# Mixture of experts: the down weights' high and low halves side by side in one tile

## The chip, the cores and the metric

One core of a Trainium2 chip runs the whole program in one launch. The metric is the device time of an execution in microseconds. The kernel before was run three times: 5881.00, 5883.54 and 5884.43 us, median 5883.54 us.

## The reference

Three layers follow each other on x of shape (16, 1024, 256): a mixture of experts, attention, and the same mixture of experts again. The change touches the mixture alone, and so acts twice:

```
x = x + 0.5 * ffn(layernorm(x))
x = x + attention(layernorm(x))
x = x + 0.5 * ffn(layernorm(x))

ffn: router_logits = x @ router_w + router_b      # 8 experts, the top 2 of each token
     activated = silu(tokens @ we_gate[e]) * (tokens @ we_up[e])     # 256 -> 256
     ff_out = (activated @ we_down[e]) * weight   # added over a token's two experts
```

## The kernel before

16384 tokens with two experts each make 32768 rows, which the kernel sorts by expert into blocks of 128 rows. The first mixture (tiles named m1...) has 264 blocks, the second (m2...) 288. Every block belongs to one expert, whose number is loaded into a register on TensorE (line 391), so that the addresses of the weights are made at run time.

Float32 products come from single-pass float32r matmuls. Each operand is held as a high half (its value copied to float32r) and a low half (what is left), and three products are summed in PSUM: high by high, high by low, low by high. With 256 input features there are two slices of 128, so six matmuls make one product; the order is the constant `HALVES`, whose pairs are (half of the activations, half of the weights).

A loop over j carries four stages of different blocks, and the order of each engine's queue is the order in which the program is written:

- TensorE (method `tensor`), iteration j: gate and up of block j in one 512-column product (L396, six matmuls), the transposes of h of block j-1 (L404, two), the transposes of x of block j+2 (L385, two), the down projection of block j-2 (L413, six matmuls of 256 columns). The first matmul of L396 waits for x's low half, that of L413 for h's low half (`h_split`) and for the output of two blocks earlier to be out of PSUM (`y_taken`). Both waits stand on the register instruction that makes the weights' address, ahead of the matmul.
- ScalarE (`scalar`): SiLU of block j (L446), the high half of x of block j+2 (L437), the copy of the down projection of block j-2 from PSUM to `yb` (L456), which signals `y_taken`.
- VectorE (`vector`): h = SiLU(gate) * up of block j (L611, `h_done`), high half (L618) and low half (L620, `h_split`) of the transposed h of block j-1, low half of x of block j+2 (L588), and in the second mixture `combine`: the weighted sum of two experts' outputs into x.
- SyncE issues the loads of blocks and the stores of `yb`; the store of a block waits for `y_taken`.
- GpSimd gathers, in the second mixture, the rows of earlier outputs (L699) for `combine`.

`combine` acts on groups of 512 tokens. `schedule` places a group's two "add" events at two successive iterations; each is two multiply-adds at L599 and, after a wait, two at L602. They stand behind L588 in VectorE's queue.

The expert weights are loaded and split once, before the loop, by `weight_hi` and `split_weight`, which write to the places listed in `self.shares`.

The lines that say how the down projection is made:

```
HALVES = ((0, 0), (0, 1), (1, 0)) * 2
...
self.wdn = [sb(f"wdn{i}", [128, 2, E * D], F32R) for i in range(2)]
...
for k, (p, q) in enumerate(HALVES):
    ins = e.matmul(bank[6 + i % 2][:, 0:D], self.hT[:, i % 2, p, 128 * (k // 3):128 * (k // 3) + 128],
                   self.wdn[q][:, k // 3, bass.ds(expert[i] * D, D)], start=(k == 0), stop=(k == 5))
```

Of the kernel before, what the change touches and what calls it, by code (L numbers as in the profile page):

```python
# [7 lines left out]
F32R = mybir.dt.float32r  # L8
# [3 lines left out]
ALU = mybir.AluOpType  # L12
AX = mybir.AxisListType

D = 256
# [97 lines left out]
class Moe:  # L113
# [3 lines left out]
    def __init__(self, nc, sig, NT, xin, out, xs, ys, cst, w, begin, tag, tables=None, routes=None):  # L117
# [14 lines left out]
        def sb(name, shape, dt=F32):  # L132
            return ctx.enter_context(nc.sbuf_tensor(tag + name, shape, dt))
        self.wgu = [sb(f"wgu{i}", [128, 2, E * 512], F32R) for i in range(2)]
        self.wdn = [sb(f"wdn{i}", [128, 2, E * D], F32R) for i in range(2)]
        self.wst = sb("wst", [128, 4, 2, D])
        self.ident = sb("ident", [128, 128])
        self.tri, self.ones = sb("tri", [128, 128], BF16), sb("ones", [128, 128], BF16)
# [49 lines left out]
        self.xg_turned, self.xg_hi, self.xg_lo = (sig.new("m_" + n, NB) for n in ("xg_turned", "xg_hi", "xg_lo"))  # L188
        self.gu_done, self.silu, self.h_done = (sig.new("m_" + n, NB) for n in ("gu_done", "silu", "h_done"))
        self.h_turned, self.h_split = (sig.new("m_" + n, NB) for n in ("h_turned", "h_split"))  # L190
        self.y_done, self.y_taken = (sig.new("m_" + n, NB) for n in ("y_done", "y_taken"))
        self.events = {} if tables else self.schedule()
        if not tables:
            per = shares_of(NG, CBF)
# [6 lines left out]
        for x in range(E):  # L201
            for h in range(2):
                self.shares.append((w["gu"[h]][x], [t[:].rearrange("p k (e h n) -> p k e h n", e=E, h=2)[:, :, x, h, :] for t in self.wgu]))
            self.shares.append((w["d"][x], [t[:].rearrange("p k (e n) -> p k e n", e=E)[:, :, x, :] for t in self.wdn]))

    def route_memory(self, sb):
        NT, Z, XB = self.NT, self.Z, self.XB
# [127 lines left out]
    def tensor(self, e, w, bank):  # L335
        NG, NB, Z = self.NG, self.NB, self.Z
        fence(w, self.begin)
        w.wait_ge(*self.loaded.at(48 if self.routed else 96))
        for g in range(0 if self.routed else NG + 4):
            if 0 <= (i := g - 2) < NG:  # L340
                z, xb = i % Z, i % self.XB
                w.wait_ge(*self.normed.at(i + 1))
                for k in range(2):
                    w.wait_ge(*self.xT_full.at(2 * (i - 2) + k + 1))
                    for t in range(4):
                        ins = e.transpose(bank[2 * (i % 2) + k][:, 128 * t:128 * t + 128],
                                          self.X[:, xb, t, 128 * k:128 * k + 128], self.ident[:])
                    ins.then_inc(self.x_turned.sem, 1)
                lgb = bank[4 + i % 2]
                w.wait_ge(*self.xT_full.at(2 * i + 2))  # L350
                w.wait_ge(*self.lg_taken.at(i - 1))
                for t in range(4):
                    for k in range(2):
                        ins = e.matmul(lgb[:, E * t:E * t + E], self.xT[:, z, k, 128 * t:128 * t + 128], self.rw[:, k, :],
                                       start=(k == 0), stop=(k == 1))
                ins.then_inc(self.logits.sem, 1)
            if 0 <= (i := g - 3) < NG:
                z = i % Z
                rkb = bank[6 + i % 2]
                r4 = rkb[:, 0:32].rearrange("p (t e) -> p t e", t=4)  # L360
                w.wait_ge(*self.consts.at(2))
                w.wait_ge(*self.picked.at(i + 1))
                w.wait_ge(*self.rk_taken.at(i - 1))
                e.matmul(r4, self.tri[:], self.O[:, z], start=True, stop=False)
                for t in range(3):
                    e.matmul(r4[:, t + 1:4, :], self.ones[:], self.O[:, z, t:t + 1, :].to_broadcast([128, 3 - t, E]),
                             start=False, stop=(t == 2))
                for t in range(4):
                    ins = e.matmul(rkb[:, 32:40], self.ones[:], self.O[:, z, t, :], start=(t == 0), stop=(t == 3))
                ins.then_inc(self.ranked.sem, 1)  # L370

        w.wait_ge(*self.bounded.at(1))
        e.matmul(bank[4][0:1, 0:NBLK], self.dl[:], self.begun[:], start=True, stop=True).then_inc(self.tables_full.sem, 1)
        w.wait_ge(*self.tabled.at(1))
        w.wait_ge(*self.w_lo.at(24))
        if not self.routed:
            w.wait_ge(*self.xT_full.at(2 * NG))
            w.wait_ge(*self.rk_taken.at(NG))
        expert = {}

        def turn_x(j):
            w.wait_ge(*self.xg_in[j % self.NX].at(16 * (j // self.NX + 1)))
            w.wait_ge(*self.xg_lo.at(j - 1))
            for k in range(2):
                ins = e.transpose(bank[j % 2][:, 128 * k:128 * k + 128], self.xg[:, j % self.NX, 128 * k:128 * k + 128], self.ident[:])  # L385
            ins.then_inc(self.xg_turned.sem, 1)
        turn_x(0)
        turn_x(1)
        for j in range(NB + 2):
            if j < NB:  # L390
                expert[j] = e.value_load(self.tabE[0:1, j:j + 1], min_val=0, max_val=E - 1)
                gu = bank[2 + j % 2]
                w.wait_ge(*self.xg_lo.at(j + 1))
                w.wait_ge(*self.h_done.at(j - 1))
                for k, (p, q) in enumerate(HALVES):
                    ins = e.matmul(gu, self.xgT[:, j % 3, p, 128 * (k // 3):128 * (k // 3) + 128],  # L396
                                   self.wgu[q][:, k // 3, bass.ds(expert[j] * 512, 512)], start=(k == 0), stop=(k == 5))
                ins.then_inc(self.gu_done.sem, 1)
            if 1 <= j < NB + 1:
                i = j - 1  # L400
                w.wait_ge(*self.h_done.at(i + 1))
                w.wait_ge(*self.h_split.at(i - 1))
                for k in range(2):
                    ins = e.transpose(bank[4 + i % 2][:, 128 * k:128 * k + 128], self.hb[:, i % 2, 128 * k:128 * k + 128], self.ident[:])  # L404
                ins.then_inc(self.h_turned.sem, 1)
            if j + 2 < NB:
                turn_x(j + 2)
            if j >= 2:
                i = j - 2
                w.wait_ge(*self.h_split.at(i + 1))  # L410
                w.wait_ge(*self.y_taken.at(i - 1))
                for k, (p, q) in enumerate(HALVES):
                    ins = e.matmul(bank[6 + i % 2][:, 0:D], self.hT[:, i % 2, p, 128 * (k // 3):128 * (k // 3) + 128],  # L413
                                   self.wdn[q][:, k // 3, bass.ds(expert[i] * D, D)], start=(k == 0), stop=(k == 5))
                ins.then_inc(self.y_done.sem, 1)


    def scalar(self, e, w, bank):
# [23 lines left out]
        for j in range(NB + 2):  # L442
            if j < NB:
                w.wait_ge(*self.gu_done.at(j + 1))
                w.wait_ge(*self.h_done.at(j - 1))
                e.activation(self.sg[:, j % 2], bank[2 + j % 2][:, 0:256], ACT.Silu).then_inc(self.silu.sem, 1)  # L446
            if j == 4:
                w.wait_ge(*self.gate_diff.at(1))
                e.activation(self.G[:, :, 1], self.G[:, :, 1], ACT.Exp).then_inc(self.gate_exp.sem, 1)
            if j + 2 < NB:  # L450
                split_x(j + 2)
            if j >= 2:
                i = j - 2
                w.wait_ge(*self.y_done.at(i + 1))
                w.wait_ge(*self.y_out[i % self.NYB].at(16 * (i // self.NYB)))
                e.activation(self.yb[:, i % self.NYB], bank[6 + i % 2][:, 0:D], ACT.Copy).then_inc(self.y_taken.sem, 1)  # L456

    def weight_hi(self, e, w, i):
        w.wait_ge(*self.w_in[i % 4].at(16 * (i // 4 + 1)))
# [3 lines left out]
    def vector(self, e, w, bank, own):  # L463
# [143 lines left out]
        for j in range(NB + 2):  # L607
            if j < NB:
                w.wait_ge(*self.silu.at(j + 1))
                w.wait_ge(*self.h_turned.at(j - 1))  # L610
                e.tensor_tensor(self.hb[:, j % 2], self.sg[:, j % 2], bank[2 + j % 2][:, 256:512], ALU.mult).then_inc(self.h_done.sem, 1)  # L611
            if j == 4:
                self.weights_of(e, w, own)
            if 1 <= j < NB + 1:
                i = j - 1
                w.wait_ge(*self.h_turned.at(i + 1))
                w.wait_ge(*self.y_done.at(i - 1))
                k = own.end(e.tensor_copy(self.hT[:, i % 2, 0], bank[4 + i % 2][:, 0:256]))  # L618
                w.wait_ge(*k)
                e.tensor_tensor(self.hT[:, i % 2, 1], bank[4 + i % 2][:, 0:256], self.hT[:, i % 2, 0].bitcast(F32), ALU.subtract).then_inc(self.h_split.sem, 1)  # L620
            if j + 2 < NB:
                split_x(j + 2)
            combine(j)
        for j in range(NB + 2, max(self.events, default=0) + 1):
            combine(j)
# [1175 lines left out]
```

## Time and profile before

| what | us |
|---|---|
| runs: lowest, median, highest | 5881.00, 5883.54, 5884.43 |
| the profiled execution: its own time | 5887.21 |
| its span, first to last instruction | 5885.3 |
| loop of the first mixture, about | 360 to 1040 |
| attention, about | 1040 to 5080 |
| loop of the second mixture, about | 5080 to 5852 |
| last gathers and sums | 5852 to 5885 |

Times in the profile count from the first instruction of the span. PE is TensorE's matmuls, PEld its weight loads, which run beside them, DVE is VectorE, ACT ScalarE, POOL GpSimd. "L413" is line 413 of the kernel. A group of rows "x6" is six instructions that follow each other; its time runs from the first start to the last end, so successive groups overlap where matmuls are pipelined. Spacing is therefore read from starts. What stands in brackets is the engine's idle time before the row and what ended it; "issue" means that nothing in the profile ended it.

### The profile page before, as it was taken

Reading aid. Unit: us, or ns where it says so; the run is one execution under the profiler, and the core shown is the slowest. Engines: PE = TensorE matmul, PEld = TensorE weight load, DVE = VectorE, ACT = ScalarE, POOL = GpSimd, SP = SyncE. Lnnn points to the kernel's source line nnn. Section 1 sums busy time; section 2 is a strip of 40 time slices with the busy share of each in tenths; the row PEclk is TensorE's granted clock in tenths of the full one; section 3 lists DMA queues with packets and bytes.
Section 4 is the critical chain, followed back from the end, with each engine's and each line's share of the span. In section 5 each row is a group of like instructions: output and inputs, shape, how many; then the busy total and the mean of one; then the engine's idle time right before and its main releaser. Section 6 shows DMA issues by size and latency. Waiting matters only on the chain.

```text
span 5885.3 us, 114753 instructions
## 1 busy us (share of the span) xinstructions
PE 5403.7 (92%) x35920; PEld 3230.8 (55%) x35920; DVE 4596.3 (78%) x14385; ACT 3307.3 (56%) x6581; POOL 2830.4 (48%) x2873
## 2 busy tenths in 40 slices
PE   5559999389999999999999999999999999699997
PEld 5558888133444444444444444444444444588886
DVE  7735555577888888888888888888888887555776
ACT  1124444146666666666667666666676666344443
POOL 6740000253647657566475564765756433300455
PEclk9999999688999999999999999999999999799998
DMA  5533333543545555555455454555554543433777
GB/s 173 171 109 105 105 105 102 137 99 77 135 99 129 115 113 123 108 120 126 100 125 115 111 132 103 127 115 111 129 106 111 111 81 67 149 104 119 233 245 228
DMA packets 538508, 731.84 MB, mean 124 GB/s; under 512 B 80281, under 2 KB 454209, under 8 KB 537921
## 3 DMA queue, kind: packets, MB, share of 16 engines
q1 hardware_dynamic: 488768, 590.22, 41.5%
q0 software_dynamic: 49152, 134.28, 7.7%
q8 instruction: 309, 5.06, 0.4%
q14 instruction: 279, 2.28, 0.2%
HBM read 426.70 MB, written 297.53 MB: 123 GB/s over the span
## 4 chain that ended last, share of the span: by engine, by line
PE 70%; POOL 15%; DVE 6%; issue 4%; DMA 3%; SPq 1%; ACT 1%; POOLq 0%; DVEq 0%; ACTq 0%
PE psum L396 13%; PE psum L1315 13%; PE psum L1166 13%; PE psum L1175 10%; PE psum L413 7%; POOL xs L658 4%; PE psum L1179 3%; DVE at_mx L1456 3%; PE psum L385 2%; PE psum L404 2%; POOL at_xT L1616 2%; PE psum L1223 2%; POOL at_Sd L1694 2%; DMA at_xT<-ys,at_yib 2%; POOL at_XR L1625 1%
## 5 line engine op out<-in xcount | busy, mean ns | idle before, releaser
L1379 ACT ACTIVATE at_P<-psum 128x512 f32<-128x512 f32 x4096 | 2125.7, 602 | 981.5 <-PE psum L1175 565.5
L1456 DVE TENSOR_REDUCE at_mx<-psum 128x4 f32<-128x512 f32 x3584 | 2219.1, 681 | 266.1 <-PE psum L1166 260.4
L1166 PE MATMUL psum<-at_kst,at_qst 96*128 96x128 bf16 (+3 forms) x7168 | 1599.0, 293 | 52.3 <-DVE at_mx L1456 29.4
L1175 PE MATMUL psum<-at_qst,at_kst 99*128 99x512 bf16 (+3 forms) x5120 | 1463.5, 319 | 53.8 <-ACT at_P L1379 53.7
L1166 PEld LDWEIGHTS psum<-at_kst,at_qst 96*128 96x128 bf16 x7168 | 617.9, 99 | 1319.4 <-DVE at_mx L1456 509.4
L1315 PE MATMUL psum<-at_P,at_V 128*17 128x512 f32 x8192 | 1092.5, 605 | 0.0
L1694 POOL TENSOR_TENSOR at_Sd<-at_Sd,at_m 128x1024 f32<-128x1024 f32 x256 | 484.2, 1897 | 819.1 <-DVE at_m L1465 818.1
L1175 PEld LDWEIGHTS psum<-at_qst,at_kst 99*128 99x128 bf16 x5120 | 491.4, 98 | 198.8 <-ACT at_P L1379 85.5
L1179 PE MATMUL psum<-at_ident,at_Sd 128*128 128x128 f32 x2048 | 565.8, 276 | 0.0
L1451 DVE CUSTOM_DVE_ANT_0 at_Sd<-psum,at_Dm 128x128 f32<-128x128 f32 x2048 | 443.1, 287 | 90.3 <-PE psum L1166 90.1
L699 POOL DMA_INDIRECT m2Y<-ys,m2yi x256 | 246.8, 964 | 511.5 <-ACT m2X L456 434.0
L396 PE MATMUL psum<-m2wgu,m2xgT 128*128 x1728 | 457.0, 400 | 6.5 <-issue 4.7
L396 PE MATMUL psum<-m1wgu,m1xgT 128*128 x1584 | 415.8, 398 | 0.4 <-DVE m1xgT L588 0.3
L1654 POOL TENSOR_TENSOR at_qs<-at_qs,at_pt 128x1024 f32<-128x1024 f32 x120 | 256.4, 2137 | 225.1 <-ACT at_pt L1352 223.4
L1352 ACT ACTIVATE at_pt<-at_qs 128x1024 bf16<-128x1024 f32 x256 | 273.7, 1070 | 140.1 <-POOL at_qs L1654 89.5
L396 PEld LDWEIGHTS psum<-m2wgu,m2xgT 128*128 128x128 f32 x1728 | 307.0, 190 | 67.4 <-issue 15.1
L1654 POOL TENSOR_TENSOR at_pt<-at_qs,at_pt 128x1024 bf16<-128x1024 f32 x120 | 256.0, 2134 | 163.6 <-ACT at_pt L1352 161.9
L1604 POOL MEMSET at_half<- 128x8 f32 x1 | 0.1, 107 | 668.7 <-issue 668.7
L1179 PEld LDWEIGHTS psum<-at_ident,at_Sd 128*128 128x128 f32 x2048 | 290.7, 142 | 54.9 <-issue 0.6
L611 DVE TENSOR_TENSOR m1X<-m1X,psum 128x256 f32<-128x256 f32 x264 | 111.1, 421 | 266.4 <-ACT m1X L446 266.4
L1315 PEld LDWEIGHTS psum<-at_P,at_V 128*17 128x17 f32 x8192 | 136.7, 95 | 325.2 <-issue 316.4
L396 PEld LDWEIGHTS psum<-m1wgu,m1xgT 128*128 128x128 f32 x1584 | 280.1, 189 | 49.3 <-issue 1.2
(267 smaller groups left out, 8125.5 us busy)
## 6 DMA issues: line engine op xcount, KB each, us to landing
parts<-at_pt SPq DMA_DIRECT2D x768, 128.0 KB
at_qst<-parts SPq DMA_DIRECT2D x768, 128.0 KB
at_kst<-parts SPq DMA_DIRECT2D x128, 384.0 KB
m2X<-xs SPq DMA_DIRECT2D x288, 128.0 KB, 2.4
ys<-m2X SPq DMA_DIRECT2D x288, 128.0 KB, 1.7
m1X<-xs SPq DMA_DIRECT2D x264, 128.0 KB, 2.1
ys<-m1X SPq DMA_DIRECT2D x264, 128.0 KB, 1.7
at_kst<-parts SPq DMA_DIRECT2D x128, 256.0 KB
```

The costliest lines, as they stand in the source:

```text
L396: ins = e.matmul(gu, self.xgT[:, j % 3, p, 128 * (k // 3):128 * (k // 3) + 128], self.wgu[q][:, k // 3, bass.ds(expert[j] * 512, 512)], st ...
L413: ins = e.matmul(bank[6 + i % 2][:, 0:D], self.hT[:, i % 2, p, 128 * (k // 3):128 * (k // 3) + 128], self.wdn[q][:, k // 3, bass.ds(expert ...
L1166: ins = e.matmul(bank[z % 4][:, col - 512 * u:col - 512 * u + ln], self.qst[0:96, s, side, 128 * t:128 * t + 128], self.kst[0:96, s, 1 - s ...
L1175: ins = e.matmul(turns[a % 3][:, q0 - 512 * qh:q0 - 512 * qh + ln], self.kst[0:99, s, side, 128 * kb:128 * kb + 128], self.qst[0:99, s, 1 ...
L1179: ins = e.transpose(turns[a % 3][:, 128 * (kb % 4):128 * (kb % 4) + 128], self.Sd[:, (2 * p + hh) % 4, kb, :], self.ident[:])
L1315: ins = e.matmul(V[c:c + 17, :], self.V[:, b % 2, kb, 2 * (p % 8) + hh, :], self.P[:, self.p_slot(p, kb, hh) % NP, 512 * qh:512 * qh + 512 ...
L1352: e.activation(self.pt[:, j % 2, c], self.qs[:, i % 2], ACT.Copy).then_inc(self.part_hi.sem, 1)
L1379: e.activation(self.P[:, i % NP, 512 * qh:512 * qh + 512], turns[a % 3], ACT.Exp).then_inc(self.taken.sem, 1)
L1451: ins = e.tensor_tensor_reduce(self.Sd[:, (2 * p + hh) % 4, 4 * u + t, :], of[:, t], self.Dm[:], 1.0, LOWEST, ALU.mult, ALU.max, accum_out ...
L1456: e.tensor_reduce(self.mx[:, p % 2, hh, 8 * o + 4 * u:8 * o + 4 * u + 4], of, op=ALU.max, axis=AX.X).then_inc(self.s_read.sem, 1)
L1654: e.tensor_tensor(pt[:, j % 2, 2] if c else self.qs[:, i % 2], self.qs[:, i % 2], pt[:, j % 2, c], ALU.subtract).then_inc(self.part_lo.sem, 1)
L1694: e.tensor_tensor(sd, sd, self.m[:, p % 2, 8 * hh:8 * hh + 8].rearrange("p (t o) -> p t o", o=1).to_broadcast([128, 8, 128]), ALU.subtract ...
```

## The change

The down weights' two halves become one tile, with the 256 columns of the high half of an expert followed by the 256 of its low half. h's high half multiplies both at once in a 512-column matmul; its products with the low half land in the upper half of the PSUM bank. h's low half multiplies the high half alone, 256 columns. Four matmuls take the place of six. The two halves of the bank are then added: ScalarE copies the lower half to `yb` as before and signals `y_copied`; VectorE adds the upper half to it and signals `y_taken`. The high half of h moves from VectorE to ScalarE, where it stands between SiLU and the copy of x, and signals `h_hi`.

```diff
-        self.wdn = [sb(f"wdn{i}", [128, 2, E * D], F32R) for i in range(2)]
+        self.wdn = sb("wdn", [128, 2, E * 2 * D], F32R)
...
-            self.shares.append((w["d"][x], [t[:].rearrange("p k (e n) -> p k e n", e=E)[:, :, x, :] for t in self.wdn]))
+            self.shares.append((w["d"][x], [self.wdn[:].rearrange("p k (e q n) -> p k e q n", e=E, q=2)[:, :, x, q, :] for q in range(2)]))
...
                 w.wait_ge(*self.h_split.at(i + 1))
                 w.wait_ge(*self.y_taken.at(i - 1))
-                for k, (p, q) in enumerate(HALVES):
-                    ins = e.matmul(bank[6 + i % 2][:, 0:D], self.hT[:, i % 2, p, 128 * (k // 3):128 * (k // 3) + 128],
-                                   self.wdn[q][:, k // 3, bass.ds(expert[i] * D, D)], start=(k == 0), stop=(k == 5))
+                for k in range(2):
+                    for p, n in ((0, 2 * D), (1, D)):
+                        ins = e.matmul(bank[6 + i % 2][:, 0:n], self.hT[:, i % 2, p, 128 * k:128 * k + 128],
+                                       self.wdn[:, k, bass.ds(expert[i] * 2 * D, n)], start=(k == 0 and p == 0), stop=(k == 1 and p == 1))
                 ins.then_inc(self.y_done.sem, 1)
...
+            if 1 <= j < NB + 1:
+                i = j - 1
+                w.wait_ge(*self.h_turned.at(i + 1))
+                w.wait_ge(*self.y_done.at(i - 1))
+                e.activation(self.hT[:, i % 2, 0], bank[4 + i % 2][:, 0:256], ACT.Copy).then_inc(self.h_hi.sem, 1)
...
-                e.activation(self.yb[:, i % self.NYB], bank[6 + i % 2][:, 0:D], ACT.Copy).then_inc(self.y_taken.sem, 1)
+                e.activation(self.yb[:, i % self.NYB], bank[6 + i % 2][:, 0:D], ACT.Copy).then_inc(self.y_copied.sem, 1)
...
-                w.wait_ge(*self.h_turned.at(i + 1))
+                w.wait_ge(*self.h_hi.at(i + 1))
                 w.wait_ge(*self.y_done.at(i - 1))
-                k = own.end(e.tensor_copy(self.hT[:, i % 2, 0], bank[4 + i % 2][:, 0:256]))
-                w.wait_ge(*k)
                 e.tensor_tensor(self.hT[:, i % 2, 1], bank[4 + i % 2][:, 0:256], self.hT[:, i % 2, 0].bitcast(F32), ALU.subtract).then_inc(self.h_split.sem, 1)
             if j + 2 < NB:
                 split_x(j + 2)
+            if j >= 2:
+                i = j - 2
+                w.wait_ge(*self.y_copied.at(i + 1))
+                e.tensor_tensor(self.yb[:, i % self.NYB], bank[6 + i % 2][:, D:2 * D], self.yb[:, i % self.NYB], ALU.add).then_inc(self.y_taken.sem, 1)
             combine(j)
```

On TensorE, one block's down projection and what follows it in the second mixture, in the kernel before (ISA and REGISTER_ALU make the run-time address, and the wait stands on the first of them):

```order
L413 ISA [waits m_y_taken,m_h_split]
L413 MATMUL psum<-m2wdn,m2hT 128x256
L413 REGISTER_ALU
L413 MATMUL psum<-m2wdn,m2hT 128x256 x2
L413 ISA
L413 MATMUL psum<-m2wdn,m2hT 128x256
L413 REGISTER_ALU
L413 MATMUL psum<-m2wdn,m2hT 128x256 x2
L391 TENSOR_LOAD m2tabE
L391 ISA x2
L396 ISA [waits m_xg_lo]
```

and the same place in the changed kernel, where the line numbers are one or two higher:

```order
L415 ISA [waits m_y_taken,m_h_split]
L415 MATMUL psum<-m2wdn,m2hT 128x512
L415 MATMUL psum<-m2wdn,m2hT 128x256
L415 ISA
L415 MATMUL psum<-m2wdn,m2hT 128x512
L415 MATMUL psum<-m2wdn,m2hT 128x256
L392 TENSOR_LOAD m2tabE
L392 ISA x2
L397 ISA [waits m_xg_lo]
```

Two matmuls and two register instructions are gone between the wait for `h_split` and the load of the next block's expert (L391, then L392).

On VectorE, one iteration of the second mixture with an add event, in the kernel before:

```order
L611 TENSOR_TENSOR m2X<-m2X,psum 128x256 [waits m_silu]
L618 CAST m2hT<-psum 128x256 [waits m_y_done,m_h_turned]
L620 TENSOR_TENSOR m2hT<-psum,m2hT 128x256 [waits dve_steps]
L588 TENSOR_TENSOR m2xgT<-psum,m2xgT 128x256 [waits m_gu_done,m_xg_hi]
L599 SCALAR_TENSOR_TENSOR m2X<-m2Y,m2G,m2X 128x256 [waits m_y_in2,m_xc_in2]
L599 SCALAR_TENSOR_TENSOR m2X<-m2Y,m2G,m2X 128x256
L602 SCALAR_TENSOR_TENSOR m2X<-m2Y,m2G,m2X 128x256 [waits dve_steps]
L602 SCALAR_TENSOR_TENSOR m2X<-m2Y,m2G,m2X 128x256
```

and in the changed kernel:

```order
L618 TENSOR_TENSOR m2X<-m2X,psum 128x256 [waits m_h_turned,m_silu]
L625 TENSOR_TENSOR m2hT<-psum,m2hT 128x256 [waits m_y_done,m_h_hi]
L595 TENSOR_TENSOR m2xgT<-psum,m2xgT 128x256 [waits m_gu_done,m_xg_hi]
L631 TENSOR_TENSOR m2X<-psum,m2X 128x256 [waits m_y_copied]
L606 SCALAR_TENSOR_TENSOR m2X<-m2Y,m2G,m2X 128x256 [waits m_y_in0,m_xc_in0]
L606 SCALAR_TENSOR_TENSOR m2X<-m2Y,m2G,m2X 128x256
L609 SCALAR_TENSOR_TENSOR m2X<-m2Y,m2G,m2X 128x256 [waits dve_steps]
L609 SCALAR_TENSOR_TENSOR m2X<-m2Y,m2G,m2X 128x256
```

The low half of h (L620, then L625) has come one place forward, right behind the product h; the sum of the outputs (L631) stands new between the low half of x and the adds.

## Rows read from the trace of the kernel before

**Rows 1.** The page, part 1: busy time, share of the span and instructions of each engine.

```profile
PE 5403.7 (92%) x35920; PEld 3230.8 (55%) x35920; DVE 4596.3 (78%) x14385; ACT 3307.3 (56%) x6581; POOL 2830.4 (48%) x2873
```

**Rows 2.** Windows: stretch, its length, then PE, PEld, DVE, ACT, POOL busy (xinstructions), clock, DMA.

```profile
600.00:800.00 200.00, 200.00 (x1260) 174.80 (x1260) 119.31 (x316) 90.82 (x236) 0.00 (x0) 1.00 0.34 104
5200.00:5400.00 200.00, 200.00 (x1262) 175.67 (x1261) 118.76 (x315) 91.14 (x237) 0.00 (x0) 1.00 0.34 105
5400.00:5780.00 380.00, 375.49 (x2276) 321.11 (x2275) 286.56 (x755) 164.07 (x427) 186.67 (x194) 1.00 0.75 231
```

**Rows 3.** Timeline, second mixture, no add events: start us, length us, engine, line.

```profile
5302.34 0.42 DVE L611 TENSOR_TENSOR m2X<-m2X,psum 128x256 f32<-128x256 f32 x1 [1.00 <-ACT m2X L446]
5302.36 0.38 ACT L437 ACTIVATE m2xgT<-psum 128x256 fp32r<-128x256 f32 x1
...
5302.87 1.56 PE L396 MATMUL psum<-m2wgu,m2xgT 128*128 x6
5303.07 0.38 ACT L456 ACTIVATE m2X<-psum 128x256 f32<-128x256 f32 x1 [0.33 <-PE psum L413]
5303.13 0.42 DVE L620 TENSOR_TENSOR m2hT<-psum,m2hT 128x256 fp32r<-128x256 f32 x1
5303.47 0.41 DVE L588 TENSOR_TENSOR m2xgT<-psum,m2xgT 128x256 fp32r<-128x256 f32 x1
...
5304.27 0.38 PE L404 MATMUL psum<-m2ident,m2X 128*128 128x128 f32 x2
...
5304.48 0.38 PE L385 MATMUL psum<-m2ident,m2X 128*128 128x128 f32 x2
...
5304.60 0.78 PEld L413 LDWEIGHTS psum<-m2wdn,m2hT 128*128 128x128 f32 x6
...
5305.30 1.24 PEld L396 LDWEIGHTS psum<-m2wgu,m2xgT 128*128 128x128 f32 x6
5305.42 1.55 PE L396 MATMUL psum<-m2wgu,m2xgT 128*128 x6
```

**Rows 4.** Groups by line of 5100 to 5780, VectorE: count, busy and mean, idle before.

```profile
L611 DVE TENSOR_TENSOR m2X<-m2X,psum 128x256 f32<-128x256 f32 x260 | 108.9, 419 | 204.4 <-ACT m2X L446 204.0
...
L599 DVE SCALAR_TENSOR_TENSOR m2X<-m2Y,m2G,m2X 128x256 f32<-128x256 f32 x93 | 40.5, 476 | 0.0
```

**Rows 5.** Timeline, second mixture, one group's two add events.

```profile
5701.47 0.87 DVE L599 SCALAR_TENSOR_TENSOR m2X<-m2Y,m2G,m2X 128x256 f32<-128x256 f32 x2
...
5702.97 1.23 PEld L396 LDWEIGHTS psum<-m2wgu,m2xgT 128*128 128x128 f32 x6
...
5703.17 0.41 DVE L611 TENSOR_TENSOR m2X<-m2X,psum 128x256 f32<-128x256 f32 x1
...
5703.95 0.42 DVE L620 TENSOR_TENSOR m2hT<-psum,m2hT 128x256 fp32r<-128x256 f32 x1
...
5704.81 0.78 PEld L413 LDWEIGHTS psum<-m2wdn,m2hT 128*128 128x128 f32 x6
...
5705.72 1.23 PEld L396 LDWEIGHTS psum<-m2wgu,m2xgT 128*128 128x128 f32 x6
...
5706.33 0.41 DVE L611 TENSOR_TENSOR m2X<-m2X,psum 128x256 f32<-128x256 f32 x1
...
5707.11 0.42 DVE L620 TENSOR_TENSOR m2hT<-psum,m2hT 128x256 fp32r<-128x256 f32 x1
...
5707.67 0.77 PEld L413 LDWEIGHTS psum<-m2wdn,m2hT 128*128 128x128 f32 x6
...
5708.79 1.20 PEld L396 LDWEIGHTS psum<-m2wgu,m2xgT 128*128 128x128 f32 x6 [0.35 <-issue]
```

**Rows 6.** Line L413: its register instructions on TensorE's queue, ns min/median/max.

```profile
L413 PEldq ALU_OP  x1104: 32/32/33, 369.4 to 5851.6; - x184
```

**Rows 7.** Timeline, end of the second mixture: the last output's copy and the gathers behind it.

```profile
5852.36 0.38 ACT L456 ACTIVATE m2X<-psum 128x256 f32<-128x256 f32 x1 [2.11 <-PE psum L413]
...
5855.40 0.94 POOL L699 DMA_INDIRECT m2Y<-ys,m2yi  x1 [11.39 <-DMA ys<-m2X]
```

More of the change, by code:

```diff
@@ L190, in __init__ @@
         self.h_turned, self.h_split = (sig.new("m_" + n, NB) for n in ("h_turned", "h_split"))
-        self.y_done, self.y_taken = (sig.new("m_" + n, NB) for n in ("y_done", "y_taken"))
+        self.y_done, self.y_copied, self.y_taken = (sig.new("m_" + n, NB) for n in ("y_done", "y_copied", "y_taken"))
+        self.h_hi = sig.new("m_h_hi", NB)
         self.events = {} if tables else self.schedule()
```

## The prediction
> **What bounds the kernel now.** I read four views: the page for the shares, the windows to find stretches of one pace, then the timeline inside one period of a calm and of a loaded stretch, and the groups by line for counts. The page puts TensorE first, at 92% [rows 1], but what matters is what ends a wait in each stretch. Look at the windows for TensorE's busy time against the stretch's length: in 600 to 800 (first mixture) and 5200 to 5400 (second mixture, no adds yet) it is 200.00 of 200.00, while VectorE works 119 and ScalarE 91 [rows 2]. There TensorE alone sets the pace, 2.55 us from one block's gate and up matmuls to the next's [rows 3], and work moved between VectorE and ScalarE costs nothing.
>
> From 5400 on the adds run. The same kind of window holds 2276 matmuls in 380 us; at the calm pace, 200/1262 = 0.1585 us each, they would need 360.7 [rows 2]. **19.3 us are lost there.** Line L599 ran 93 times up to 5780, four times for a group of 512 tokens, so 23 groups [rows 4]: 0.84 us each.
>
> The timeline of one group shows how. First loads of L396 come at 5702.97, 5705.72 and 5708.79 [rows 5]: 2.75 and 3.07 us apart where 2.55 is the calm pace, 0.72 lost. VectorE starts the product h (L611) at 5703.17 and again at 5706.33: an iteration with adds takes it 3.16 us, of which the adds are 1.70 (from 5701.47 to 5703.17). So h's low half (L620), which TensorE's down projection waits for, ends at 5704.37, then at 5707.53. The next block's first load of L396 follows 1.35 and 1.26 us after that [rows 5]. In the calm stretch the same distance is 1.75 (5303.55 to 5305.30) [rows 3]. I read about 1.3 us as the least TensorE needs from L620's end to the next block: its queue is in order, the wait for h stands on a register instruction, and the load of the next expert's number stands behind it. So L620 has some 0.45 us to spare, and what it is later than that TensorE loses. In the first event the down projection's loads start at 5704.81, 0.44 after L620, and still the next loads begin 0.91 after them, where 0.70 is the calm distance (5304.60 to 5305.30).
>
> **The change, part by part.**
>
> *Matmuls, 552 blocks.* The columns are the same: six of 256 before, two of 512 and two of 256 now. Six of 512 take 1.40 us from the start of L396 to that of L404, 0.2333 each [rows 3]. The loads of the six of 256 are spread over 0.70 us, 0.1167 each. The new four then take 2 x 0.2333 + 2 x 0.1167 = 0.70: nothing saved. The other way to read it is what is left of a period: 2.55 less 1.40 less two pairs of transposes at 0.21 is 0.73, or 0.122 each; the new four would take 0.71 and save 0.02. I take 0.006 a block, nearer to zero, since the loads' row is direct and the remainder carries the rounding of several starts: **-3.3 us**, bounds 0 and -11. The two weight loads that go were beside matmuls: a load lasts about 0.2 us, and yet loads of L413 follow each other every 0.12.
>
> *The high half of h leaves VectorE, the sum of outputs comes.* One operation of about 0.42 us goes and one comes; the nearest row for the sum is L611, one operand in PSUM and one beside it, 419 ns [rows 4]. VectorE's work stays. Its order changes. Operations that don't wait for each other start 0.34 apart (L620 to L588); L620 had to wait for the high half and starts 0.79 after L611, not 0.68 [rows 3]. Now it comes right behind L611 and ends 0.34 + 0.42 = 0.76 after its start instead of 1.21: **0.45 us earlier**.
>
> *ScalarE* gets one more copy of 0.38 us, like L437 [rows 3]. It stands behind SiLU and needs only transposes that are done by then; h's high half is ready some 0.4 after SiLU's end, when VectorE has done L611. The copy of x moves back by about 0.35, but VectorE's low half of x, now second behind L611, still ends earlier than before. With 91 of 200 us busy [rows 2], ScalarE has room for 79 more blocks' copies, 30 us.
>
> *The new wait.* The sum needs ScalarE's copy of the lower half, which ends at 5303.45, 1.11 us after L611 starts [rows 3]. VectorE is free at about 1.03, so it waits about 0.1, with the next adds and the next L611 queued behind. The adds then start 1.49 after L611, where they could start 1.47 before. Where VectorE is late already, in the second event, the copy is long done: four operations at 0.34 and the adds of 1.70 make 3.06 instead of 3.16.
>
> *The loaded stretch.* In a group's second event h's low half comes 0.45 + 0.10 - 0.02 = 0.53 us earlier. Between it and the next block's loads two matmuls and two register instructions fall away; one of the latter is 32 ns [rows 6], so 0.06 at least, and at most the 0.42 by which 5707.67 to 5708.79 exceeds 0.70 [rows 5]. I take 0.15, nearer the instruction's own row. Of 0.84 us a group 0.68 goes, times 23: **-15.6 us**. Bounds: 0.45 alone, -10.4; all of it, -19.3. What is late next is the rest, 0.16, if any.
>
> *The ends.* The last output of each mixture is stored one sum later: its copy ends at 5852.74 and the gathers behind the store start at 5855.40 [rows 7]. 0.45 twice: **+0.9**. The gathers inside the loop also wait for `y_taken`, 0.45 later; the adds never waited for them up to 5780 (L599's idle time is 0.0 [rows 4]), so that costs nothing while gathers keep a block's distance. If that cover went, each group would lose up to 0.45, 10 us in all.
>
> Sum: -15.6 - 3.3 + 0.9 = -18.0 us. The profiled execution took 5887.2 us (span 5885.3), 3.7 above the median of 5883.5; the terms don't hang on that offset, so the changed kernel is forecast at **5865.5 us** as a median (5869.2 against the execution).
>
> **The rivals.**
>
> *The stalls stay.* If what TensorE waits for in the loaded stretch is VectorE's throughput (the product h itself, L611), an earlier L620 buys nothing. For it: L611 comes 0.61 later in each event than the calm pace has it. Against it: the 1.3 us that recurs from L620's end. Time: 5883.5 - 3.3 + 0.9 = 5881.1, no measurable change.
>
> *A narrow matmul gets cheaper beside a wide one.* If the 256-column matmuls are held at 0.117 to 0.122 by the pace of their loads, then behind a wide one they could fall to the closest spacing in these rows, 0.105 to 0.11 for the loads of L404 and L385. Two a block, some 0.009 each: 10 us more, 5855.5. Against it: 0.1167 is half of 0.2333, as columns would make it.
>
> *Loads in line with matmuls.* Were a weight load to stop the array, the two that go would be worth 2 x 552 x 0.11 = 121 us: 5744. The rows speak against it: take 0.11 from the 0.117 of L413 and almost nothing would be left for 256 columns. The Trainium skill, TensorE: Matmul & The Clock Gate, in Part 3 under "The mechanism", says that a weight load overlaps matmuls in flight only where it goes to other row groups, and these loads take all rows. By that rule the time would be this rival's; the trace disagrees, with loads 0.12 us apart beside matmuls equally dense.
>
> *Slower: the sum waits for ScalarE.* ScalarE now has four operations in a row. If the copy of the lower half slips by one of them, 0.38 us, VectorE stands idle with adds behind it in both events: 2 x 23 x 0.38 = 17.5 us more than now and no gain from L620, since the next L611 is later by as much. 5883.5 + 17.5 - 3.3 + 0.9 = 5898.6. It decides once the copy ends about 1.6 us after L611's start; today it is 1.11, and it is released by TensorE, not by ScalarE's queue [rows 3]. So it is unlikely.
>
> **How the numbers follow.** Chances: forecast 0.65, stalls stay 0.17, narrow matmuls cheaper 0.10, loads in line 0.02, slower 0.06. The forecast's own range is 5854 (all 19.3, and 11 for the matmuls) to 5874 (10.4 and nothing). To hold eight in ten it must reach towards the stalls that stay and the cheaper matmuls: 5853 to 5881. 0.2%, about what a measurement of this kernel tells from no change, is 11.8 us, so faster means under 5871.7: nearly all of the forecast, 0.63, with 0.10 and 0.02, 0.75. Within 0.2%: 0.17 and the forecast's weak end, 0.02, 0.19. Slower: 0.06.
>
> **What would show it.** In the changed profile: TensorE still 200 of 200 in 600 to 800, with 14 matmuls a block in an unchanged 2.54 to 2.55 us; h's low half ending 0.76 us after the product's start; in the loaded stretch blocks nearly at the calm pace and the 19.3 us down to a few. Wrong would be: blocks of 3.07 us still there (then L620 was not the cause), a calm period shorter by over 0.02 (the loads or narrow matmuls count), or VectorE idle over 0.3 us ahead of the sum in add iterations.

## The result and the profile after

The changed kernel took 5863.75 us (median of 11 runs, 5859.21 to 5871.94) against 5883.54 (median of 11, 5877.95 to 5888.60): a ratio of 0.9969, 95% interval 0.9960 to 0.9979. That is 19.8 us less, where 18.0 were forecast. The profiled execution took 5860.53 us with a span of 5858.5, 26.7 less than that of before, where the medians differ by 19.8; 2.5 of the 26.7 lie in attention, which the change doesn't alter. So I go by the stages below and, for the whole, by the medians.

The page, part 1, answers to [rows 1]:

```profile
PE 5384.6 (92%) x34816; PEld 3167.9 (54%) x34816; DVE 4597.5 (78%) x14385; ACT 3401.2 (58%) x7133; POOL 2826.8 (48%) x2873
```

TensorE has 1104 matmuls fewer, two for each of 552 blocks, VectorE the same count as before, ScalarE 552 operations more. The windows, as in [rows 2]:

```profile
600.00:800.00 200.00, 200.00 (x1104) 167.76 (x1103) 118.77 (x316) 103.91 (x316) 0.00 (x0) 1.00 0.34 105
5200.00:5400.00 200.00, 200.00 (x1113) 168.56 (x1111) 119.49 (x316) 104.48 (x317) 0.00 (x0) 1.00 0.34 105
5400.00:5780.00 380.00, 379.71 (x2084) 316.20 (x2082) 297.97 (x795) 197.12 (x597) 202.34 (x213) 1.00 0.81 247
```

TensorE is without a pause in the two calm stretches, as before, and the clock granted is full. In the third it now idles 0.3 us instead of 4.5. ScalarE's 80 copies more in 200 us add 13 busy us, not 30, because they overlap their neighbours.

The timeline of a calm block of the second mixture, which answers to [rows 3]:

```profile
5291.48 0.38 ACT L453 ACTIVATE m2hT<-psum 128x256 fp32r<-128x256 f32 x1
5291.62 0.42 DVE L618 TENSOR_TENSOR m2X<-m2X,psum 128x256 f32<-128x256 f32 x1 [0.96 <-ACT m2X L448]
...
5291.95 0.42 DVE L625 TENSOR_TENSOR m2hT<-psum,m2hT 128x256 fp32r<-128x256 f32 x1
...
5292.29 0.42 DVE L595 TENSOR_TENSOR m2xgT<-psum,m2xgT 128x256 fp32r<-128x256 f32 x1
5292.34 0.38 ACT L463 ACTIVATE m2X<-psum 128x256 f32<-128x256 f32 x1 [0.20 <-PE psum L415]
5292.75 0.42 DVE L631 TENSOR_TENSOR m2X<-psum,m2X 128x256 f32<-128x256 f32 x1
```

h's low half (L625) ends at 5292.37, 0.75 after the product L618 starts. L595 ends at 5292.71, ScalarE's copy L463 at 5292.72, and the sum L631 starts at 5292.75: it waits 0.04.

The timeline of a group's two add events, which answers to [rows 5]:

```profile
5597.05 0.87 DVE L606 SCALAR_TENSOR_TENSOR m2X<-m2Y,m2G,m2X 128x256 f32<-128x256 f32 x2
...
5598.50 1.25 PEld L397 LDWEIGHTS psum<-m2wgu,m2xgT 128*128 128x128 f32 x6
...
5598.75 0.41 DVE L618 TENSOR_TENSOR m2X<-m2X,psum 128x256 f32<-128x256 f32 x1
...
5599.08 0.42 DVE L625 TENSOR_TENSOR m2hT<-psum,m2hT 128x256 fp32r<-128x256 f32 x1
...
5601.05 1.23 PEld L397 LDWEIGHTS psum<-m2wgu,m2xgT 128*128 128x128 f32 x6
...
5601.78 0.41 DVE L618 TENSOR_TENSOR m2X<-m2X,psum 128x256 f32<-128x256 f32 x1
...
5602.11 0.42 DVE L625 TENSOR_TENSOR m2hT<-psum,m2hT 128x256 fp32r<-128x256 f32 x1
...
5603.64 1.22 PEld L397 LDWEIGHTS psum<-m2wgu,m2xgT 128*128 128x128 f32 x6
```

The first loads of L397 come 2.55 and 2.59 us apart, where [rows 5] had 2.75 and 3.07. In the second event they follow 1.11 after the end of L625, where 1.26 was read before. The product still starts 3.03 after the one before it, 3.16 in [rows 5]: VectorE is nearly as late as it was, only h's low half is not.

To size a stretch I count a fixed number of blocks, because a window fixed in time holds more blocks once they are quicker: 135 of them from the first add, from one first load of the gate and up weights to another. TensorE's loads in the timeline, before and then after:

```profile
5442.64 1.24 PEld L396 LDWEIGHTS psum<-m2wgu,m2xgT 128*128 128x128 f32 x6
...
5805.84 1.24 PEld L396 LDWEIGHTS psum<-m2wgu,m2xgT 128*128 128x128 f32 x6
```

```profile
5433.46 1.23 PEld L397 LDWEIGHTS psum<-m2wgu,m2xgT 128*128 128x128 f32 x6
...
5778.07 1.23 PEld L397 LDWEIGHTS psum<-m2wgu,m2xgT 128*128 128x128 f32 x6
```

363.2 us before, 344.6 after. The calm paces come from the same loads, in the first mixture and then in the second, over 78 blocks before and then over 77 and 78 after:

```profile
600.41 1.24 PEld L396 LDWEIGHTS psum<-m1wgu,m1xgT 128*128 128x128 f32 x6
...
798.53 1.24 PEld L396 LDWEIGHTS psum<-m1wgu,m1xgT 128*128 128x128 f32 x6
...
5201.02 1.23 PEld L396 LDWEIGHTS psum<-m2wgu,m2xgT 128*128 128x128 f32 x6
...
5399.40 0.77 PEld L396 LDWEIGHTS psum<-m2wgu,m2xgT 128*128 128x128 f32 x4
```

```profile
601.93 1.24 PEld L397 LDWEIGHTS psum<-m1wgu,m1xgT 128*128 128x128 f32 x6
...
797.51 1.24 PEld L397 LDWEIGHTS psum<-m1wgu,m1xgT 128*128 128x128 f32 x6
...
5201.11 1.23 PEld L397 LDWEIGHTS psum<-m2wgu,m2xgT 128*128 128x128 f32 x6
...
5398.10 1.23 PEld L397 LDWEIGHTS psum<-m2wgu,m2xgT 128*128 128x128 f32 x6
```

Before: 198.12/78 = 2.5400 and 198.38/78 = 2.5433. After: 195.58/77 = 2.5400 and 196.99/78 = 2.5255. So the first mixture's pace did not move, and the second's fell by 0.018. Above the calm pace the 135 blocks lose 363.2 - 135 x 2.5433 = 19.9 us before and 344.6 - 135 x 2.5255 = 3.7 after. This is "the excess" below. The 135 blocks hold 25 groups.

The first mixture has no adds and an unchanged calm pace, and still it is shorter: from its first load of the gate and up weights to the last block's it takes 669.55 us where it took 672.75. The 3.2 us lie in its first seven blocks. There VectorE works out the weights of the experts' outputs once, between the product h and h's halves, so that h's low half is late there as well: it ends 3.97 us after the product's start before, 3.79 after. The timeline over two blocks there (loads, and the down projection that waits) and, as the last line, the window behind the stop, as in [rows 2]; before and then after:

```profile
375.59 1.23 PEld L396 LDWEIGHTS psum<-m1wgu,m1xgT 128*128 128x128 f32 x6
...
379.29 0.97 PE L413 MATMUL psum<-m1wdn,m1hT 128*128 x6 [1.58 <-DVE m1hT L620]
...
384.51 0.53 PEld L396 LDWEIGHTS psum<-m1wgu,m1xgT 128*128 128x128 f32 x3
...
381.00:384.40 3.40, 3.40 (x14) 2.91 (x13) 1.05 (x3) 0.77 (x2) 0.00 (x0) 0.50 0.24 80
```

```profile
374.00 1.24 PEld L397 LDWEIGHTS psum<-m1wgu,m1xgT 128*128 128x128 f32 x6
...
377.53 0.96 PE L415 MATMUL psum<-m1wdn,m1hT 128*128 x4 [1.42 <-DVE m1hT L625]
...
380.95 1.00 PEld L397 LDWEIGHTS psum<-m1wgu,m1xgT 128*128 128x128 f32 x5
...
378.40:381.00 2.60, 2.60 (x15) 2.17 (x15) 1.43 (x5) 1.26 (x4) 0.00 (x0) 1.00 0.37 112
```

The two blocks take 8.92 us before and 6.95 after. Before, TensorE idled for 1.58 us up to 379.29, where h's low half released it, and from 381.0 to 384.4 its granted clock was 0.50, the lower of its two levels (1.2 GHz instead of 2.4). After, it idled for 1.42 us up to 377.53, and the clock stayed at 1.00. Of the eleven profiles of this document the lower clock shows at this place in four, those in which VectorE makes h's high half and the expert's number is loaded behind the wait for h (the kernel before, wide_matmuls_alone, adds_spread and addresses_alone), and in none of the other seven. What decides whether the clock falls is not shown.

The end, which answers to [rows 7]:

```profile
5825.33 0.38 ACT L463 ACTIVATE m2X<-psum 128x256 f32<-128x256 f32 x1 [5.05 <-PE psum L415]
5825.75 0.42 DVE L631 TENSOR_TENSOR m2X<-psum,m2X 128x256 f32<-128x256 f32 x1 [0.21 <-ACT m2X L463]
...
5828.83 0.94 POOL L708 DMA_INDIRECT m2Y<-ys,m2yi  x1 [10.26 <-DMA ys<-m2X]
```

From the last copy to the gathers it is 3.50 us, 3.04 before: the one sum more.

### The profile page after: what moved, and what is told of

Its sections match the earlier page's. It is cut to its first block, busy times and chain, and to the rows that moved or that the text cites. A ratio compares the mean times of both kernels' runs of the same rounds, so it can differ in the third digit from the quotient of the medians.

```text
span 5858.5 us, 112547 instructions
## 1 busy us (share of the span) xinstructions
PE 5384.6 (92%) x34816; PEld 3167.9 (54%) x34816; DVE 4597.5 (78%) x14385; ACT 3401.2 (58%) x7133; POOL 2826.8 (48%) x2873
## 4 chain that ended last, share of the span: by engine, by line
PE 71%; POOL 14%; DVE 7%; issue 4%; DMA 2%; SPq 1%; ACT 1%; POOLq 0%; DVEq 0%; ACTq 0%
PE psum L1324 13%; PE psum L1175 13%; PE psum L397 13%; PE psum L1184 10%; PE psum L415 6%; POOL xs L667 4%; DVE at_mx L1465 3%; PE psum L1188 3%; PE psum L386 2%; PE psum L405 2%; POOL at_xT L1625 2%; PE psum L1232 2%; POOL at_Sd L1703 1%; PE psum L1300 1%; POOL at_XR L1634 1%
## 5 line engine op out<-in xcount | busy, mean ns | idle before, releaser
L397 PE MATMUL psum<-m2wgu,m2xgT 128*128 x1728 | 452.4, 397 | 0.3
L397 PE MATMUL psum<-m1wgu,m1xgT 128*128 x1584 | 415.0, 397 | 0.3 <-DVE m1xgT L595 0.3
L397 PEld LDWEIGHTS psum<-m2wgu,m2xgT 128*128 128x128 f32 x1728 | 305.3, 189 | 69.9 <-issue 5.9
L618 DVE TENSOR_TENSOR m1X<-m1X,psum 128x256 f32<-128x256 f32 x264 | 111.2, 421 | 258.6 <-ACT m1X L448 258.6
L397 PEld LDWEIGHTS psum<-m1wgu,m1xgT 128*128 128x128 f32 x1584 | 279.6, 188 | 59.7 <-issue 0.9
```

## The experiments

All were timed against the kernel before. Calm paces and the excess are worked out as above, each from its own profiled execution.

| run | median us | ratio, 95% interval | calm, first and second mixture | excess |
|---|---|---|---|---|
| the kernel before | 5883.54 | 1 | 2.5400, 2.5433 | 19.9 |
| the changed kernel | 5863.75 | 0.9969 (0.9960 to 0.9979) | 2.5400, 2.5255 | 3.7 |
| high_half_on_scalar | 5863.46 | 0.9971 (0.9960 to 0.9982) | 2.5400, 2.5433 | 0.9 |
| wide_matmuls_alone | 5896.72 | 1.0024 (1.0015 to 1.0034) | 2.5433, 2.5254 | 33.9 |
| adds_spread | 5862.22 | 0.9966 (0.9954 to 0.9978) | 2.5400, 2.5433 | 1.7 |
| expert_loaded_early | 5870.51 | 0.9980 (0.9971 to 0.9989) | 2.5400, 2.5434 | 11.1 |
| changed_adds_spread | 5856.17 | 0.9959 (0.9945 to 0.9972) | 2.5400, 2.5252 | 0.0 |
| sum_behind_adds | 5883.79 | 1.0001 (0.9992 to 1.0010) | 2.5433, 2.5255 | 18.6 |
| same_addresses | 5861.47 | 0.9964 (0.9950 to 0.9977) | 2.5255, 2.5255 | 6.8 |
| addresses_alone | 5883.27 | 0.9995 (0.9986 to 1.0004) | 2.5433, 2.5433 | 20.2 |
| spread_and_addresses | 5857.36 | 0.9951 (0.9937 to 0.9964) | 2.5254, 2.5252 | 0.0 |

The kernel before had medians of 5882.45 us beside the first four experiments, 5881.73 beside the next three and 5883.76 beside the last two.

**One half of the change each.** First only the high half of h, on the kernel before; the six 256-column matmuls stay and no sum is added:

```diff
+            if 1 <= j < NB + 1:
+                i = j - 1
+                w.wait_ge(*self.h_turned.at(i + 1))
+                w.wait_ge(*self.y_done.at(i - 1))
+                e.activation(self.hT[:, i % 2, 0], bank[4 + i % 2][:, 0:256], ACT.Copy).then_inc(self.h_hi.sem, 1)
...
-                w.wait_ge(*self.h_turned.at(i + 1))
+                w.wait_ge(*self.h_hi.at(i + 1))
-                k = own.end(e.tensor_copy(self.hT[:, i % 2, 0], bank[4 + i % 2][:, 0:256]))
-                w.wait_ge(*k)
```

> The kernel before with one edit: ScalarE makes h's high half, the six 256-column matmuls stay and no sum is needed, so VectorE has three operations a block instead of four. Theory (the stalls come from the low half of h being late in iterations with adds): in the loaded stretch an iteration with adds takes VectorE about 3.06 - 0.34 = 2.72 us, the low half ends 0.76 us after the product's start, and the 19.3 us lost there fall to under 4; the calm pace stays 2.54; ratio 0.9965 to 0.998 (12 to 20 us less). Rival (the matmuls' new shape is what pays): nothing here, ratio 0.999 to 1.001.

Then only the wide matmuls and the sum, with the high half back on VectorE (the changed kernel with the diff above taken back):

> The changed kernel with h's high half back on VectorE: wide matmuls and the sum of outputs, five VectorE operations a block. Theory: calm pace of the second mixture as in the changed kernel, 2.52 us, but an iteration with adds takes VectorE 3.16 + 0.34 = 3.5 us, so that each group loses about 0.84 + 0.68 - 0.24 (two register pairs less) = 1.3 us: 23 groups lose about 29 us instead of 19; with 5 us less for the calm pace, ratio 1.000 to 1.002. Rival (fewer loads and matmuls are the gain): ratio 0.996 to 0.998.

The high half alone gives what the whole change gives. VectorE has one operation less a block in that kernel; the changed kernel keeps all four and loses only 3.7, so most of it is the order. The wide matmuls alone make the kernel slower: VectorE then has five operations a block and the adds. A second add event in the timeline of that kernel (L621 is h's low half, L414 the down projection):

```profile
5584.45 1.22 PEld L396 LDWEIGHTS psum<-m2wgu,m2xgT 128*128 128x128 f32 x6 [0.26 <-issue]
...
5586.47 0.42 DVE L621 TENSOR_TENSOR m2hT<-psum,m2hT 128x256 fp32r<-128x256 f32 x1
...
5587.05 0.66 PEld L414 LDWEIGHTS psum<-m2wdn,m2hT 128*128 128x128 f32 x4 [0.47 <-issue]
5587.05 0.97 PE L414 MATMUL psum<-m2wdn,m2hT 128*128 x4 [0.24 <-DVE m2hT L621]
...
5587.94 1.23 PEld L396 LDWEIGHTS psum<-m2wgu,m2xgT 128*128 128x128 f32 x6 [0.23 <-issue]
```

3.49 us from one block to the next, 0.42 more than before. TensorE is named as waiting for L621, and 1.05 us after its end the next loads start. That is not its only wait here. From 5400 to 5780 the transposes of h (L404) wait for the product h (L612) too, which they don't in the kernel before (what waited for what: us in total, times, longest):

```profile
PEld psum L404 <- DVE m2X L612: 12.5, 25, 1.0
```

The excess of 33.9 is 1.36 a group, near the 1.3 expected; over 25 groups instead of 23 it comes to more than the 29 set down, and the ratio lies just above its range.

**What the stall hangs on.** On the kernel before, the four pairs of adds of a group go to four iterations instead of two:

```diff
-                place(g, ends[p] + 4 + i * n // len(groups), span, (span + 2, span + 3), span + 4)
+                place(g, ends[p] + 4 + i * n // len(groups), span, (span + 2, span + 3, span + 4, span + 5), span + 6)
...
-                for t in (2 * half, 2 * half + 1):
+                for t in (half,):
```

> The kernel before with a group's adds spread over four iterations, one pair of multiply-adds each, instead of two iterations with two pairs each. Nothing else moves. Theory (VectorE's burst of two heavy iterations makes the low half late): an iteration with a pair takes 1.46 + 0.85 to 1.0 us, less than the 2.55 of TensorE, so no stall is left in the loaded stretch: ratio 0.9965 to 0.998 (12 to 20 us less), calm pace 2.54. Rival (the loaded stretch is slow because its DMAs, twice as busy, slow TensorE's queue): blocks stay at 2.65 to 2.70 there, ratio 0.999 to 1.001.

And, again on the kernel before, the load of the next block's expert number goes ahead of the down projection on TensorE's queue, so that it no longer stands behind the wait for h:

```diff
-                expert[j] = e.value_load(self.tabE[0:1, j:j + 1], min_val=0, max_val=E - 1)
...
             if j + 2 < NB:
                 turn_x(j + 2)
+            if j + 1 < NB:
+                expert[j + 1] = e.value_load(self.tabE[0:1, j + 1:j + 2], min_val=0, max_val=E - 1)
```

> The kernel before with the register load of the next block's expert moved ahead of the down projection in TensorE's queue, so that it no longer stands behind the wait for h's low half. Theory (about 1.3 us from the low half's end to the next block's first load, of which the load of the register and what follows it are some 0.6): the distance falls to about 0.8, and each group's loss of 0.84 us falls to 0.2 to 0.4, 10 to 15 us less in all, ratio 0.9972 to 0.9985. Rival (the queue's order does not matter, the array waits for h itself): loss unchanged, ratio 0.999 to 1.001.

Spread adds leave 1.7 of 19.9 us, with VectorE's work unchanged: the loss is that of adds bunched in one iteration, not of VectorE's throughput. The early load leaves 11.1. In its timeline (L622 is h's low half, L415 the down projection) a second add event reads:

```profile
5709.90 0.42 DVE L622 TENSOR_TENSOR m2hT<-psum,m2hT 128x256 fp32r<-128x256 f32 x1
...
5710.46 0.77 PEld L415 LDWEIGHTS psum<-m2wdn,m2hT 128*128 128x128 f32 x6 [0.36 <-issue]
...
5711.16 1.00 PEld L396 LDWEIGHTS psum<-m2wgu,m2xgT 128*128 128x128 f32 x5
```

The next loads start 0.84 after L622's end instead of 1.26, and 0.70 after those of the down projection, which is the calm distance. So of the 1.3 us that I read as TensorE's least, some 0.4 are the register load held behind the wait: 0.42 in this event, (19.9 - 11.1)/25 = 0.35 a group on average. What is left, 0.44 a group, is a little more than the 0.2 to 0.4 expected.

**The place of the sum.** In the changed kernel L631 goes behind the adds:

```diff
-            if j >= 2:
-                i = j - 2
-                w.wait_ge(*self.y_copied.at(i + 1))
-                e.tensor_tensor(self.yb[:, i % self.NYB], bank[6 + i % 2][:, D:2 * D], self.yb[:, i % self.NYB], ALU.add).then_inc(self.y_taken.sem, 1)
             combine(j)
+            if j >= 2:
+                ...
```

> The changed kernel with VectorE's sum of the outputs placed behind the adds instead of ahead of them, so that the adds no longer wait for ScalarE's copy; the work of an iteration is the same. Theory: in the first of a group's two iterations the adds start about 0.3 us earlier but the sum follows, so VectorE ends at most 0.1 us earlier: no difference that can be measured, ratio 0.9962 to 0.9975. Rival (the new wait for the copy is what is left of the stalls): the 3.7 us lost in the loaded stretch fall to under 1.5.

That missed: all of the gain is lost. The waits of 5400 to 5780 in that kernel (engine, line, what it waited for: us in total, times, longest):

```profile
DVE m2X L606 <- DMA m2Y<-ys,m2yi: 15.0, 11, 2.7
PEld psum L405 <- DVE m2X L618: 12.3, 15, 2.2
```

and one such wait in its timeline:

```profile
5663.96 0.41 DVE L595 TENSOR_TENSOR m2xgT<-psum,m2xgT 128x256 fp32r<-128x256 f32 x1
5667.10 0.88 DVE L606 SCALAR_TENSOR_TENSOR m2X<-m2Y,m2G,m2X 128x256 f32<-128x256 f32 x2 [2.73 <-DMA m2Y<-ys,m2yi]
```

The gathers wait for `y_taken`, which the sum now gives 1.7 us later in every iteration with adds. The adds then wait for the gathers' data, and the transposes of h behind them (L405) for the product. In the changed kernel the first of these waits is:

```profile
DVE m2X L606 <- DMA m2Y<-ys,m2yi: 1.2, 4, 0.4
```

(5400 to 5778.) Up to about 5650 the groups of sum_behind_adds lose 0.4 us at most, 1.4 in the first 80 blocks; why the cover gives way from there on, and not earlier, was not tried.

**Where the calm pace comes from.** The same code runs at 2.5400 in one mixture and 2.5255 in the other. The two differ in where tiles lie in SBUF, so the transposed x and h were placed right behind the weights in both, once in the changed kernel and once in the kernel before:

```diff
+        self.xgT = sb("xgT", [128, 3, 2, 256], F32R)
+        self.hT = sb("hT", [128, 2, 2, 256], F32R)
         self.wst = sb("wst", [128, 4, 2, D])
...
-        self.xgT = sb("xgT", [128, 3, 2, 256], F32R)
-        self.hT = sb("hT", [128, 2, 2, 256], F32R)
```

> The changed kernel with the tiles of transposed x and h allocated right behind the weights, so that all operands of the wide matmuls lie at the same SBUF addresses in both mixtures; before, x and h lay elsewhere in the two. It asks why the change made a calm block of the second mixture 0.018 us shorter (2.5433 to 2.5255) and none of the first (2.5400). If the addresses of the operands decide, both calm paces come out alike, within 0.004 of each other. If something else does (the rest of the program around it), they still differ by 0.012 or more. Ratio 0.9955 to 0.9975 either way.

> The kernel before with the transposed x and h placed right behind the weights, as in same_addresses, and nothing else; six 256-column matmuls stay. If the addresses of the operands alone set the calm pace: 2.525 us a block in both mixtures where the kernel before has 2.540 and 2.543, the stalls of the add events stay or grow a little (20 to 24 us over the calm pace), the time 4 to 9 us under the kernel before, ratio 0.9985 to 0.9993. If the wide matmuls are needed for the quicker pace: calm paces of 2.540 and 2.543 as before, ratio 1.000.

TensorE's loads in the first mixture, in same_addresses and then in addresses_alone:

```profile
600.85 1.25 PEld L397 LDWEIGHTS psum<-m1wgu,m1xgT 128*128 128x128 f32 x6
...
797.84 1.23 PEld L397 LDWEIGHTS psum<-m1wgu,m1xgT 128*128 128x128 f32 x6
```

```profile
600.49 1.23 PEld L396 LDWEIGHTS psum<-m1wgu,m1xgT 128*128 128x128 f32 x6
...
798.87 1.23 PEld L396 LDWEIGHTS psum<-m1wgu,m1xgT 128*128 128x128 f32 x6
```

196.99/78 = 2.5255 and 198.38/78 = 2.5433: with the wide matmuls the new places bring the first mixture to the second's pace; with six narrow ones both mixtures stand at 2.5433, where the first had 2.5400. That step of 0.0033 can't be put down to the places: the first mixture of sum_behind_adds, with the code and the places of the changed kernel's, runs at 2.5433 too, the changed kernel's at 2.5400. So the placement alone gives nothing, and the first of the two outcomes set down for addresses_alone fell; with the wide matmuls it decides whether the quicker pace is had. The move shifts the tiles that follow it too; which of them matters was not tried. In time, 264 x 0.0145 = 3.8 us is less than these intervals can tell, and here 3.1 of it go to a larger excess.

**The adds spread in the changed kernel.** First the spread alone, then the placement as well:

> The changed kernel with a group's adds spread over four iterations, one pair of multiply-adds each. Theory (what the changed kernel still loses in the loaded stretch, 3.7 us over 135 blocks, is the same burst of adds): the loss falls to under 2 us, calm paces stay 2.54 and 2.525: 2 to 4 us less than the changed kernel, ratio to the kernel before 0.9957 to 0.9968. Rival (the rest is gathers and DMAs): no difference to the changed kernel, 0.9969.

> The changed kernel with a group's adds over four iterations and the transposed x and h right behind the weights. If the two gains add: calm pace 2.525 us a block in both mixtures, nothing over it in the loaded stretch, 264 x 0.015 = 4 us under changed_adds_spread, about 5852, ratio 0.994 to 0.996. If the quicker pace only makes the adds wait for their gathers, as the 6.8 us in same_addresses may mean: excess of 3 us or more, and a time like that of changed_adds_spread, about 5856.

Both have nothing left above the calm pace. Their medians lie 7.6 and 6.4 us under that of the changed kernel, more than the 2 to 4 expected of the spread; but each was timed beside the kernel before only, and the intervals of the ratios overlap with the changed kernel's, so the times alone don't show that they are faster than it. The placement brings the pace expected of it and no new waits, and lowers the ratio by 0.0008, 4.7 us; the intervals overlap, and the median of 5852 that I expected was not reached, so a gain of the placement is not shown in the time.

## Why the prediction was right

The measured 5863.75 us lie 1.8 under the forecast. By its own steps:

- *What bounds the loaded stretch* held. Three separate edits cut the loss, each at another place of the chain that the prediction named: h's low half earlier (0.9 of 19.9 us left), no bunch of adds (1.7 left), a shorter queue behind the wait (11.1 left). The rival that the stalls stay fell with them.
- *The stalls, -15.6*, measured -16.2, over 25 groups and not 23: 0.65 each, where 0.68 was taken. Its parts too: h's low half ended 0.75 after the product's start, where 0.76 was worked out; the step from there to the next loads fell from 1.26 to 1.11, by the 0.15 taken. The 3.7 left are not even: four blocks of 2.93 to 3.05 us between 5650 and 5778 make up 1.9, each a little after adds that waited for a gather.
- *The start of the first mixture* is in no term of the sum: -3.2, by the same late h and a clock that fell behind it.
- *The matmuls, -3.3*, measured 0 in the first mixture and 288 x 0.018 = 5.1 in the second: -5. The sum is near, the step was not. I set the loads' row (no saving) against the remainder of a period (0.02) and took a value near the first for all blocks. Each reading was near in one mixture. What failed is the premise that equal columns at equal clock take equal time: 2.5400 and 2.5255 us are 0.6% apart, and rows rounded to 0.01 us couldn't show it.
- *The ends, +0.9*: 0.46 at the one end that can be read.
- *The cover of the gathers* was priced at nothing, because the adds had never waited, and at 10 us if it went. In the changed kernel it nearly held. But when it went, in sum_behind_adds, it cost 18.6 - 3.7 = 14.9 in the 135 blocks, not 10. The sum is 1.7 us later there, not 0.45, so this is no test of the 10 itself; but one late gather held the adds for 2.7 us, longer than the sum was late. An idle time of 0.0 says that a transfer is in time, not by how much.
- *Loads in line* fell: two loads fewer a block leave the first mixture at 2.5400, where this rival needed 0.22 less. The Trainium skill, TensorE: Matmul & The Clock Gate, in Part 3 under "The mechanism", has loads overlap matmuls in flight only in other row groups. The first paragraph of that part of the Trainium skill also lets a load go ahead of matmuls where it goes to the background weight buffer. Against the "only" the measurement decides; which buffer the loads here went to no run shows.
- *The sum waits for ScalarE* fell: in the groups by line of 5100 to 5780 the idle time ahead of L631 is 10.0 us in 267, 0.04 each, and 0.05 at most in the 135 blocks. *A narrow matmul cheaper beside a wide one* would have come in both mixtures, and the first gained nothing; its 5855.5 us were not reached. By the mean distances between load starts in the calm stretch, of the second mixture's 18 ns a block some 12 are the down projection's and 6 lie at L397, which the change leaves as it was.

```profile
L631 DVE TENSOR_TENSOR m2X<-psum,m2X 128x256 f32<-128x256 f32 x267 | 112.9, 423 | 10.0
```

Of the two halves of the change, the high half's move to ScalarE carries the gain: alone it gives as much as the whole. The wide matmuls give 5 us in the second mixture and cost 3.3 of it again: 2.8 of excess (3.7 against 0.9) and 0.5 at the end that can be read.

That the sum came within 1.8 us is in part luck. The parts that the two profiles show come to about -24 (16.2, 3.2 and 5.1 less, the ends more), and the medians differ by 19.8. The profiled execution of before lay 3.7 over its median, that of after 3.2 under its own, so single executions can't settle parts of a few us.

## What to carry to other kernels

Where an engine that works without a pause loses time in bursts, look for the one operation whose end it waits for and count what stands between that end and the next block on its in-order queue; moving one operation off ahead of it, spreading the burst, or shortening that queue each cut the loss here (the shorter queue by some half), and the spreading alone needs no new operation. Fewer matmuls with the same columns save little (here nothing and 0.7%), and the sum they need must find room on another engine. A cover that shows no waits is to be measured, by making the transfer late, before more is put on top of it.

## What was unexpected of the hardware

The pace of the same matmuls depends on where tiles lie in SBUF: 2.5400 against 2.5255 us a block, 0.6%, for one and the same code at the full granted clock (1.00), and moving two tiles takes the one to the other. With six narrow matmuls instead of four the same move brings no quicker pace. It shows at most positions of the block by a few ns a matmul. What in the placement does it was not found.

A stop of TensorE can cost more than its length. Behind the one of 1.58 us at the start of the first mixture, in the kernel before, the granted clock was 0.50 for 3.4 us, and the block there took 4.11 us (380.40 to 384.51) instead of 2.54; behind the one of 1.42 us in the changed kernel it stayed at 1.00.
